# Convolution and gate kernel: the convolution's weights by input channel, one scale applied at their split, two banks taken at once, the mixing on VectorE, the gate scaling spread

**Trace summary.** How to read it: one execution, slowest core, us unless ns; L and a number is a source line. 1 busy time by engine, 2 the same in 40 slices (tenths; PEclk the granted TensorE clock), 3 DMA queues, 4 the chain that set the end, 5 groups by cost and what they waited for, 6 DMA issues and landing times.

```text
span 1988.5 us, 27693 instructions
## 1 busy us (share of the span) xinstructions
PE 1906.0 (96%) x9114; PEld 936.3 (47%) x9114; DVE 1611.6 (81%) x2206; ACT 1018.5 (51%) x1458; POOL 326.5 (16%) x241
## 2 busy tenths in 40 slices
PE   4898899999999998998999999999999999999997
PEld 4634344444444443444554545454545454545453
DVE  7689997888688868977888888888888888888885
ACT  4825564446445531345555555555555555555553
POOL 1000110011001100112222222222122222121312
PEclk9999999999999999999999999999999999999999
DMA  6224325443543363427353535263635353544441
GB/s 218 88 74 143 111 108 197 152 135 120 201 149 116 117 215 111 122 68 197 75 117 73 117 68 122 64 125 64 121 69 118 72 112 78 106 84 101 89 85 21
DMA packets 264939, 224.86 MB, mean 113 GB/s; under 512 B 142549, under 2 KB 225386, under 8 KB 264618
## 3 DMA queue, kind: packets, MB, share of 16 engines
q1 hardware_dynamic: 247210, 190.19, 38.5%
q10 hardware_dynamic: 17024, 33.56, 4.6%
q0 software_dynamic: 640, 0.28, 0.2%
HBM read 157.39 MB, written 66.59 MB: 113 GB/s over the span
## 4 chain that ended last, share of the span: by engine, by line
PE 53%; DVE 1%; ACT 0%; POOL 0%; issue 0%; POOLq 0%; DVEq 0%; ACTq 0%
PE pg L1759 37%; PE px L1810 8%; PE pu L1787 4%; PE pu L1777 2%; PE pu L1800 1%; POOL al L1428 0%; DVE ex L1663 0%; ACT ex L1511 0%; DVE mg L1651 0%; ACT ah L1516 0%; POOLq L1264 0%; ACT L1511 0%; DVE mg L1648 0%; ACT lin_right L1498 0%; ACT sf L1495 0%
## 5 line engine op out<-in xcount | busy, mean ns | idle before, releaser
L511 PE MATMUL kp<-chs,wring 128*128 128x512 f16 x1984 | 616.7, 387 | 20.4 <-DVE work_room L565 7.4
L511 PE MATMUL kp<-cls,wring 128*128 128x512 f16 x992 | 384.1, 387 | 0.0
L511 PEld LDWEIGHTS kp<-chs,wring 128*128 128x128 f16 x1984 | 191.2, 96 | 274.7 <-issue 28.5
L1428 POOL TENSOR_TENSOR al<-ex,ah 128x512 f16<-128x512 f32 x128 | 163.7, 1279 | 604.6 <-ACT ah L1516 604.6
L1759 PE MATMUL pg<-nh,y_room 128*128 128x512 f16 x768 | 259.8, 379 | 0.1
L1759 PE MATMUL pg<-ch,y_room 128*128 128x512 f16 x768 | 259.8, 379 | 0.0
L425 ACT ACTIVATE chs<-work_room 128x1048 f16<-128x1048 f32 (+1 forms) x104 | 112.0, 1077 | 247.7 <-PE kp L511 197.5
L1663 DVE SCALAR_TENSOR_TENSOR ex<-ex,mask_t 128x512 f32<-128x512 f32 x128 | 138.1, 1079 | 48.1 <-ACT ex L1511 43.9
L431 DVE TENSOR_TENSOR cls<-work_room,chs 128x1048 f16<-128x1048 f32 (+1 forms) x104 | 146.9, 1414 | 34.2 <-ACT chs L425 34.2
L1516 ACT ACTIVATE ah<-ex 128x512 f16<-128x512 f32 x128 | 80.6, 629 | 173.3 <-DVE ex L1663 173.3
L511 PEld LDWEIGHTS kp<-cls,wring 128*128 128x128 f16 x992 | 95.7, 96 | 123.1 <-issue 2.5
(11 more groups left out here) (269 smaller groups left out, 3301.1 us busy)
## 6 DMA issues: line engine op xcount, KB each, us to landing
wring<-tap_scratch SPq DMA_DIRECT2D x57, 512.0 KB, 3.6
wring<-tap_scratch SPq DMA_DIRECT2D x24, 768.0 KB, 4.3
conv_scratch<-y_room ACTq DMA_DIRECT2D x8, 2048.0 KB, 11.0
spare<-h_scratch SPq DMA_DIRECT2D x32, 512.0 KB, 5.1
spare<-in_adj SPq DMA_DIRECT2D x64, 256.0 KB, 6.2
out_t<-in_x SPq DMA_DIRECT2D x128, 128.0 KB, 3.0
xc_t<-conv_scratch SPq DMA_DIRECT2D x32, 512.0 KB, 8.8
adj_t<-in_adj SPq DMA_DIRECT2D x64, 256.0 KB, 7.1
```

Of the source, the lines that this page charges most:

```text
L511: last = nc.tensor.matmul(kp[(2 * leaf + ob) % KRING][:, :, :], w[:, t, k, ob * P:(ob + 1) * P], x[:, :, k, t:t + E], start=(i == 0), stop ...
L1428: nc.gpsimd.tensor_tensor(al[m % 2][:, :], ex[m % 2][:, :], ah[m % 2][:, :], ALU.subtract)\
```

**Old kernel.**

| what | before |
|---|---|
| median of 3 runs | 1988.47 us (1987.98 to 1990.32) |
| profiled execution: its time, its span | 1990.47 us, 1988.5 us |
| TensorE busy | 1906.0 us (96%) |
| VectorE busy | 1611.6 us (81%) |
| ScalarE busy | 1018.5 us (51%) |
| GpSimd busy | 326.5 us (16%) |
| mean granted TensorE clock | 0.99 |

**Reference program.**

```python
h  = relu(layernorm(x))
xc = transpose(h)
y  = relu(bn(conv1d(xc, conv1_w)))                    # 256 -> 256, one tap
x_conv = transpose(relu(bn(conv1d(y, conv2_w, pad=8)) + xc))   # 256 -> 256, 17 taps
s  = h @ w_se.T + b_se;  A = exp(-dist(s)) * adj
x_nmp = A @ relu(h @ w_msg.T + b_msg)
gi = cat(x_conv, x_nmp) @ w_ih.T + b_ih;  gh = h @ w_hh.T + b_hh
out = x + gru_cell(gi, gh, h)
```

**Patch.** The second layer's weights arrive laid out by input channel, taps in the order even, odd, last, and are loaded straight into the three tables. The 17 groups of turning matmuls on TensorE, the copies of them by ScalarE and the two row maxima on VectorE are gone. One scale for all taps comes from the sums of squares of the tables (ScalarE), a maximum over partitions through one matmul, and a few small VectorE operations; ScalarE and VectorE apply it when they split the taps. VectorE takes the two banks of a leaf with one instruction. The mixing that GpSimd did is done by VectorE. In the last pass the scaling steps of the gates move to later leaves, and the row of message bounds is moved by GpSimd's queue instead of SyncE's.

```diff
-W2_TOP = 11
+W2_TOP = 13
-        kp = [ctx.enter_context(nc.psum_tensor(f"kp{i}", [P, G, E], F32)) for i in range(KRING)]
+        kpair = [ctx.enter_context(nc.psum_tensor(f"kpair{i}", [P, KD, G, E], F32)) for i in range(KRING // KD)]
+        kp = [kpair[i // KD][:, i % KD, :, :] for i in range(KRING)]
...
# dve_take
-            for ob in range(KD):
-                dve.wait_ge(prod_ready, 2 * leaf + ob + 1)
-                wait(dve, vector_took, taken_by_vector(leaf, ob) - 2)
-                one = bank(leaf, ob)
-                both = one.unsqueeze(1).broadcast_to([P, 2, N])
+            dve.wait_ge(prod_ready, 2 * leaf + KD)
+            wait(dve, vector_took, taken_by_vector(leaf, 0) - 1)
+            one = kpair[leaf % 2][:, :, :, :].rearrange("p o g r -> p o (g r)")
+            both = one.unsqueeze(2).broadcast_to([P, KD, 2, N])
...
-                    v.tensor_tensor(acc[:, ob, half, :], one, fin[:, ob, 0, :], ALU.add).then_inc(vector_took, 1)
+                v.tensor_tensor(acc[:, :, half, :], one, fin[:, :, 0, :], ALU.add).then_inc(vector_took, KD)
...
             if p in (11, 20):
-                for ob in range(KD):
-                    dve.wait_ge(vector_took, taken_by_vector(leaf, ob))
-                    to = fin if p == 11 else top
-                    v.tensor_tensor(to[:, ob, :, :], top[:, ob, :, :], acc[:, ob, :, :], ALU.add).then_inc(mixed, 1)
+                dve.wait_ge(vector_took, taken_by_vector(leaf, KD - 1))
+                to = fin if p == 11 else top
+                v.tensor_tensor(to[:, :, :, :], top[:, :, :, :], acc[:, :, :, :], ALU.add).then_inc(mixed, 1)
-        def pool_mix(pool, leaf):
-            for ob in range(KD):
-                pool.wait_ge(mixed, 4 * g + (0 if p == 11 else 2) + ob + 1)
-                nc.gpsimd.tensor_tensor(to[:, ob, :, :], low[:, ob, :, :], acc[:, ob, :, :], ALU.add).then_inc(low_mixed, 1)
+        def dve_mix(dve, leaf):
+            dve.wait_ge(mixed, 2 * g + (1 if p == 11 else 2))
+            nc.vector.tensor_tensor(to[:, :, :, :], low[:, :, :, :], acc[:, :, :, :], ALU.add).then_inc(low_mixed, 1)
...
# act_tap_high, dve_tap_rest
-                last = nc.scalar.activation(wh[...], view, ACT.Copy)
+                last = nc.scalar.activation(wh[...], view, ACT.Copy, scale=w2scale[:, 0:1])
-                last = nc.vector.tensor_tensor(o, view, h, ALU.subtract)
+                last = nc.vector.scalar_tensor_tensor(out=o, in0=view, scalar=w2scale[:, 0:1], in1=h,
+                                                      op0=ALU.mult, op1=ALU.subtract)
...
# loads (SyncE)
-            for ob in range(KD):
-                sp.dma_start(raw2[ob][:, :, :], io["conv2_w"][ob * P:(ob + 1) * P, :, :]).then_inc(s[f"raw2_in{ob}"], 16)
+            for i, (table, taps) in enumerate(tables):
+                sp.dma_start(flat_table(table), io["conv2_w"][:, taps, :].rearrange("p t n -> p (t n)"))\
+                    .then_inc(s[f"raw2_in{i}"], 16)
...
# start, ScalarE
-                if 2 <= i <= len(shares):
-                    for c in range(shares[i - 2], shares[i - 1]):
-                        act.wait_ge(s["turned"], KD + c + 1)
-                        nc.scalar.activation(moves[c][1], wt_bank[(KD + c) % KRING][:, :, :], ACT.Copy).then_inc(s["moved"], 1)
+                if 2 <= i < 5:
+                    tap_norm(i - 2)      # Square with accum_out over one table
+                if i == 5:
+                    nc.scalar.activation(w2norm[:, :], w2sum[:, :], ACT.Sqrt).then_inc(s["w2_rooted"], 1)
-                if i >= G + 1 and i < G + 3:
-                    act_tap_high(act, i - G - 1)
+                if G <= i < G + 2:
+                    act_tap_high(act, i - G)
...
# start, VectorE
-                    row_power(0)                         # i == 1
-                    row_power(1)                         # i == 3
-                if i == G:
-                    dve.wait_ge(s["moved"], len(moves))
-                    v.tensor_tensor(pair[:, :, :], even[:, :, :], odd[:, :, :], ALU.add).then_inc(s["pairs_ready"], 1)
-            v.tensor_tensor(gbc[:, :, :], pair[:, 0::2, :], pair[:, 1::2, :], ALU.add).then_inc(gbc_ready, 1)
-            dve_tap_sum(dve, 0)
+                if i == 4:
+                    v.tensor_tensor(pair[:, :, :], even[:, :, :], odd[:, :, :], ALU.add).then_inc(s["pairs_ready"], 1)
+                    tap_sum_of_squares()
+                if i == 5:
+                    tap_norm_diagonal()
+                    v.tensor_tensor(gbc[:, :, :], pair[:, 0::2, :], pair[:, 1::2, :], ALU.add).then_inc(gbc_ready, 1)
+                if i == 6:
+                    tap_scale()          # waits for the matmul of i == 7 below
+                    dve_tap_sum(dve, 0)
...
# start, TensorE
-                if i < len(shares):
-                    scaled_turns(shares[i - 1], shares[i])
+                if i == 7:
+                    nc.tensor.matmul(norm_row, ones[:, :], wdiag[:, :], start=True, stop=True).then_inc(s["norm_spread"], 1)
...
# last pass, VectorE
+                if p in (12, 21):
+                    dve_mix(dve, leaf - 1)
-                    if p == 7:
+                    if p == 8:
                         gate_scales()
-                    if p == 8:
+                    if p == 9:
                         gate_scaled()
-                    if p in (9, 10):
-                        gate_input_scaled(3 * (p - 9), 3 * (p - 8))
-                    if p == 11:
+                    if p in (11, 13):
+                        gate_input_scaled(0 if p == 11 else 3, 3 if p == 11 else NHH)
+                    if p == 14:
                         gate_biases()
```

More of the change, by code:

```diff
@@ L229, in convolution_phase @@
         first_x = xa + [carve(work_room, after_raw + i * NB * D, (NB, D))[0] for i in range(G - 2)]
-        first_h32 = [h32, carve(work_room, KD * D * TAPS, (KD, N))[0]]
+        first_h32 = [h32, carve(work_room, 8 * KD * D, (KD, N))[0]]
         first_hh, first_hl = ([t[:, i, :, :].rearrange("p g w -> p (g w)")[:, 0:KD * N].rearrange("p (k n) -> p k n", k=KD)
                                for i in range(XRING)] for t in (chs, cls))
-        assert KD * D * TAPS + KD * N <= after_raw
+        assert 8 * KD * D + KD * N <= after_raw
         x_of = lambda j: first_x[j] if j < G else xa[j % 2]
@@ L535, in dve_take @@
             v = nc.vector
-            fin_of = lambda k, ob: 16 * g + 2 * k + ob + 1
-            for ob in range(KD):
-                dve.wait_ge(prod_ready, 2 * leaf + ob + 1)
-                wait(dve, vector_took, taken_by_vector(leaf, ob) - 2)
-                one = bank(leaf, ob)
-                both = one.unsqueeze(1).broadcast_to([P, 2, N])
[L542 to L548, removed]
-                    v.tensor_tensor(acc[:, ob, half, :], one, fin[:, ob, 0, :], ALU.add).then_inc(vector_took, 1)
[L550 to L555, removed]
-                else:
[L557 to L565, removed]
@@ L566, in dve_take @@
-            if p in (11, 20):
-                for ob in range(KD):
-                    dve.wait_ge(vector_took, taken_by_vector(leaf, ob))
-                    to = fin if p == 11 else top
-                    v.tensor_tensor(to[:, ob, :, :], top[:, ob, :, :], acc[:, ob, :, :], ALU.add).then_inc(mixed, 1)
-        def pool_mix(pool, leaf):
+            fin_done = lambda k: 16 * g + 2 * k + KD
+            dve.wait_ge(prod_ready, 2 * leaf + KD)
+            wait(dve, vector_took, taken_by_vector(leaf, 0) - 1)
@@ new lines, in dve_take @@
+            one = kpair[leaf % 2][:, :, :, :].rearrange("p o g r -> p o (g r)")
+            both = one.unsqueeze(2).broadcast_to([P, KD, 2, N])
+            half = p % 3 - 1
+            if p // 3 in (0, 3, 6):
+                dve.wait_ge(scalar_took, taken_by_scalar(leaf - p % 3, KD - 1))
+                if p in (19, 20):
+                    dve.wait_ge(fin_ready, fin_done(2 + half))
+                v.tensor_tensor(acc[:, :, half, :], one, fin[:, :, 0, :], ALU.add).then_inc(vector_took, KD)
+            elif p == 3:
+                wait(dve, fin_ready, fin_done(5 - 8) if g else 0)
+                v.tensor_tensor(top[:, :, :, :], both, acc[:, :, :, :], ALU.add).then_inc(vector_took, KD)
+            elif p == 6:
+                wait(dve, fin_ready, fin_done(7 - 8) if g else 0)
+                v.tensor_tensor(low[:, :, :, :], both, acc[:, :, :, :], ALU.add).then_inc(vector_took, KD)
+            else:
+                to = {1: top, 2: low, 4: fin, 5: acc, 7: top, 8: low}[p // 3]
+                if p in (12, 21):
+                    dve.wait_ge(mixed, 2 * g + (1 if p == 12 else 2))
+                if p in (15, 24):
+                    dve.wait_ge(low_mixed, 2 * g + (1 if p == 15 else 2))
+                if p % 3 == 0:
+                    v.tensor_tensor(to[:, :, :, :], both, to[:, :, :, :], ALU.add).then_inc(vector_took, KD)
+                else:
```

(117 more changed lines are left out.)

2 lines of the change are left out of this document (1 added, 1 removed).

**Forecast.** TensorE was taken to set the time from the second pass on, so only its idle places could pay: start 13, first pass 6, last pass 5, sum 24 us, 1988 - 24 = 1964 us; range 1948 to 1978 us.

**After the run.** Run time went down by 0.99%.

The changed kernel takes 1969.34 us (median of 4 runs, 1968.73 to 1969.95) against 1988.92 us (4 runs) before: ratio 0.9901, 95% interval 0.9885 to 0.9917, faster by 19.6 us. The profiled execution has a span of 1967.6 us, 20.9 us less.

What follows compares the result with a forecast made beforehand.

Steps and rivals of the forecast that it cites:

- 13 us at the start: Start, up to the first product at 102.00 us: shorter rounds and table sums off the path, 13 us off.
- 6 in the first pass: First pass, VectorE busy 172.75 of 180 us: mixing moved to VectorE and paired takings together gain 6 us.
- 5 in the last: Last pass, 764 to 784 us, TensorE busy 13.28 of 20 us: gate scales one leaf later take 5 us off.
- TensorE's turning of the second layer's weights: Start, first eight batches: 5.49 us of TensorE a round leaves; ScalarE then sets some 6 us, where near 9.
- TensorE's other work in an old round: Start, rounds of the first eight batches: about 4.3 us of TensorE work beside the turning.
- the sums of the tables: Start, after the last copy: sums of 4.42 and 2.28 us leave the path; no separate gain given.
- The squaring: Start, on ScalarE: squaring 4096-element tables costs an estimated 4 us each, set against the gain.
- The wait for the norm's matmul: Start: VectorE waits once for the matmul that spreads the norm, a cost given no size.
- the mixing: First pass: mixing on VectorE costs about 2.3 us but ends slowed operations, gaining 2 us per mixing, twice.
- the paired takings: First pass: VectorE taking a leaf's two banks with one instruction gains some 0.1 us per leaf.
- the wait of 2 to 4 us that was to stay: Last pass: with gate scales one leaf later VectorE has less arrears, but a 2 to 4 us wait stays.
- The rival: 88 leaves after the start: paired takings make TensorE wait 0.5 us each, 44 us, ending about 2008 us; slower 0.05.

**Why the prediction came near in time, and which of its terms were off.**

The prediction summed three gains, 13 us at the start, 6 in the first pass and 5 in the last, to 1964 us; measured were 1969.34 us, faster by 19.6 us. In the traces the terms are 15.3, 3.6 and 2.8 us, and the gate phase gave 1.1 us back. That the sum came this near is in part luck: the start gave 2.3 us more than forecast, the two passes 2.4 and 2.2 us less.

**The main cause: TensorE's turning of the second layer's weights left the start.** The prediction said that the turning, 5.49 us of TensorE in every round of one batch, held the rounds near 9 us, and that ScalarE would then set them at some 6 us. Before, TensorE's transposes of the batches started 8.79 us apart, and its timeline has no gap from 32.83 to 84.9 us; after, ScalarE's rows of the batches are 5.87 us apart, and it waits for no other engine between them:

```profile
63.72 1.04 PE L341 MATMUL turn<-ident,work_room 128*128 128x128 f32 x8
72.51 1.04 PE L341 MATMUL turn<-ident,work_room 128*128 128x128 f32 x8
```

```profile
49.41 2.06 ACT L332 ACTIVATE work_room<-work_room,ln 128x256 f32<-128x256 f32 x4
55.28 2.06 ACT L332 ACTIVATE work_room<-work_room,ln 128x256 f32<-128x256 f32 x4
```

TensorE's other work in an old round was 3.3 us (8.79 less 5.49), not the 4.3 us of the prediction, whose two parts add up to more than the round. With the turning alone put back, on an operand with the old step of 17 words and no copies on ScalarE, the rounds were 8.80 us, the first product came 14.0 us later and the kernel took 1984.37 us. Some 10 us of this are the rounds; 4.1 us come from the matmul that spreads the norm, which then stands behind the turning and which the kernel before does not have: the last batch's transposes came 12.86 us after those before them, not 8.80. Two limits lay close together. With only ScalarE's copies put back the rounds were 7.74 us and the time 1979.82 us; so, by these rounds, taking off the turning without the copies would have shortened a round by about 1 us, and the copies without the turning not at all. The put-back costs, 15.0 and 10.5 us, overlap and are not to be added.

Why the turning was so long is seen from the same matmuls on a contiguous operand: 2.84 us a round instead of 5.50, weight loads of 192 ns instead of 317. At that length they fitted beside ScalarE's rounds: with them the kernel took 1972.38 us. On the operand's step, the Trainium skill's page "SBUF — State Buffer" (section "Door 1: The DMA port swizzle") says that an access that crosses to a new 16-byte line pays a penalty. By that rule every element at a step of 17 words, 68 bytes, pays it; the two loads above agree in direction. The Trainium skill's page "TensorE: Matmul & The Clock Gate" (section "LDWEIGHTS (loading the stationary operand)") says that the columns are what a load's time goes by; its rule makes an estimate of 107 ns for 128 columns. Here two loads of 128 columns took 192 and 317 ns, and the measurement decides.

**The start gave 15.3 us instead of 13, and two of its parts were not sized.** The prediction put the row maxima that VectorE took over the weights at nothing, though the change removes them. Before, the first one held up TensorE, which could not turn weights without the scales made from it:

```profile
26.82 4.68 DVE L942 TENSOR_REDUCE w2max<-work_room 128x1 f32<-128x4352 f32 x1
32.83 3.92 PE L1193 MATMUL kp<-wring,work_room 128*128 128x128 f32 x16 [3.14 <-DVE wring L945]
```

With the turning put back but not the maxima, the third batch's transposes stood at 31.53 us instead of 36.56; 3.14 of these 5.0 us are the wait in the second line. The 5.0 us are about what the rounds leave over of the 15.3. No run put the maxima back alone, so their share is not shown. The other part, the sums of the tables moved from behind the rounds into them, was named without a size of its own. With the sums put back alone the first product came 4.0 us later (1973.13 us). This price holds beside the short rounds only: from the last batch's transposes to the first product it was 20.70 us before (81.30 to 102.00) and is 21.07 us now (65.61 to 86.68), so the whole gain of the start lies ahead of that point. The squaring, estimated at 4 us a table, took 3.60. The wait for the norm's matmul, which the prediction counted against the start, is there but short: 1.21 us.

**The first pass: 3.6 us instead of 6.** The prediction gave 4 us to the mixing and about 2 us to the paired takings. The mixing was right: with GpSimd mixing again the pass took 232.22 us instead of 228.30, 3.9 us more. A VectorE operation that met GpSimd's took 3.4 us, one alone 1.25; GpSimd's two lasted 6.60 us and the two VectorE operations beside them 6.78. The Trainium skill's page "SBUF — State Buffer" (section "SBUF: two separate sides") says that GpSimd and a VectorE operation with two SBUF inputs share a port pair as an exclusive lock. The lengths here agree with whole operations waiting. The mis-sized term is the pairing: forecast as 0.1 us a leaf, and no gain of it shows. With each bank taken singly again the pass took 228.10 us. VectorE's own saving is smaller than forecast, too: two single takings in a row took 1.27 us, a paired one 1.22. A bank that was free after the first instruction is now free only after both; that this ate up the rest was not tried by itself.

**The last pass: 2.8 us instead of 5.** The prediction wanted TensorE to wait less for VectorE once the gate scales stand one leaf later. TensorE's only waits for banks in this pass, before and then after:

```profile
766.68 0.38 PE L511 MATMUL kp<-chs,wring 128*128 128x512 f16 x1 [1.36 <-DVE work_room L555]
777.60 0.58 PE L511 MATMUL kp<-chs,wring 128*128 128x512 f16 x1 [5.37 <-DVE work_room L565]
```

```profile
741.42 0.38 PE L512 MATMUL kpair<-chs,wring 128*128 128x512 f16 x1 [0.41 <-DVE work_room L563]
749.46 0.59 PE L512 MATMUL kpair<-chs,wring 128*128 128x512 f16 x1 [2.49 <-DVE work_room L553]
```

They fall from 6.7 to 2.9 us; the wait of 2 to 4 us that was to stay is the 2.49. No run put the gate steps back, so that they are the cause is read from the traces alone. Counted from the store of the third pass to TensorE's last product, the pass became 4.75 us shorter (170.08 to 165.33 us), close to the 5 forecast. What the term left out is the end of the pass. Before, ScalarE finished the first half of the last leaf's output while TensorE multiplied the second; with both banks taken at once it finishes both halves afterwards, 2.35 us in a row. TensorE's gap ahead of the gate phase grew from 2.94 to 4.58 us, and with single takings it was 2.94 us again.

**What was not foreseen: the gate phase, 1.1 us longer, with none of its code changed.** Windows of TensorE over its beginning, before and then after (length, busy us, granted clock, DMA share, GB/s):

```profile
890.00:895.00 5.00, 2.61 (x12) 1.00 0.14 54
895.00:900.00 5.00, 4.45 (x20) 0.66 1.03 366
900.00:905.00 5.00, 4.05 (x22) 1.00 1.08 386
910.00:915.00 5.00, 3.69 (x17) 1.00 1.20 194
```

```profile
868.00:873.00 5.00, 0.94 (x5) 0.93 0.09 35
873.00:878.00 5.00, 4.48 (x16) 0.50 1.03 367
878.00:883.00 5.00, 4.72 (x24) 0.88 1.08 391
888.00:893.00 5.00, 4.03 (x11) 0.66 1.18 232
```

After the longer gap TensorE works at the lower of its two levels, 1.2 GHz, for all of one window and part of the next, where before it did for a part of one; some 15 us into the phase the clock falls again, where before it stayed at 1.00. The gap explains this only in part: with single takings, which bring the gap back to 2.94 us, the clock fell the second time as well (0.66 between 887 and 892 us) and the gate phase still took 1093.6 us, 0.6 us longer than before (one trace of each). Where the rest of the 1.1 us comes from stays open.

**The rival did not come.** Half a microsecond lost at every leaf by the paired takings would have been 12 us in each pass of 24 such leaves; the second and third passes kept their lengths to 0.03 us.

**What to carry to other kernels.**

In a start-up pipeline where two engines are both nearly full, take work off both, and price each by putting it back alone: here the second limit lay 1 us under the first. When work is put back to price it, keep its operands' steps and not only its shapes; a contiguous stand-in took half the time and nearly refuted the right theory. See also what the work that is put back holds up: here it delayed a matmul that the old kernel did not have, by 4.1 us. One instruction over two buffers frees and finishes both at the later time: here no gain of it showed in the pass, and it made the gap at the end of the stage 1.6 us longer.

**What the runs showed of the hardware that was not expected.**

- A float32 weight load of 128 columns took 192 ns from a contiguous operand and 317 ns from one with a step of 17 words (medians of 136), and 12 such matmuls took 2.84 against 5.50 us.
- Putting work back on TensorE raised its granted clock: between 30 and 45 us it was 0.82 in the changed kernel and 1.00 with the contiguous turning back. What the lower clock of the emptier start costs was not tried by itself; ScalarE set the rounds there.
